# Graph U-net with four residual norms: every U-net layer as one software pipeline over its 49 chunks, and three smaller edits behind it

### Which function is being tuned?

```python
def mp_block(bi, x, src, dst, ew, emask, n_nodes):
    for l in range(2):
        msg = jnp.where(emask[:, None], ew[:, None] * x[src], 0.0)
        agg = jax.ops.segment_sum(msg, dst, num_segments=n_nodes)
        h = jax.nn.relu(jnp.concatenate([x, agg], axis=-1) @ W1[bi, l] + b1[bi, l])
        x = x + h @ W2[bi, l] + b2[bi, l]
    return x, ew
...
x = layernorm(x + unet(x, edge_index, W1, b1, W2, b2, pool_w))      # blocks 0, 1, 2 with a top-k pooling between; 3; 4, 5 on the way up
x = layernorm(x + two_segment_sums(x, edge_index))
x = layernorm(x + relation_net(x, edge_attr_64, W1, b1, W2, b2, edge_index))
x = layernorm(x + normalised_segment_sum(x, edge_weight, src, dst))
```

### What was edited?

Every layer of the U-net becomes one pipeline: in a slot an engine takes the turn of chunk c, the first two matmuls and the relu of chunk c-1, the third matmul and the update of c-2, and the turned sums of c-3. The pipeline's first body and last body stand alone, five run as a loop. The tables `CH_A`, `CH_B`, `CH_C` place a late dense chunk's 16 matmuls (first and second of each step) at three places of slots 0 to 6; slot 7 is gone. Block 1's dense chunks are lagged by one and two. GpSimd's program of the layers stays as it was. Apart from the U-net, ATTR's sums are stored to both wide tables where a DMA copied one to the other, the sums behind L1B take their factors from a ring of seven buffers where they had three, and a wait for the dense stores moved ahead of the first of them.

```diff
-        RING = {0: "dense", 2: "dense", 4: "dense", S_L1A: "norm", S_R1: None, S_R2: "wide", S_FIN: "norm"}
+        RING = {0: "dense", 2: "dense", 4: "dense", S_L1A: "norm", S_R1: "dense", S_R2: "wide", S_FIN: "norm"}
...
+        def stored(S, kk):
+            if isinstance(S, int) and S >= S_ATTR:
+                return S * BODIES + (kk * 2 if S == S_ATTR else kk + BODIES)
+            return S * BODIES + kk
...
-            act.wait_ge(tab_out[u], 16 * (S * BODIES + kk))
+            act.wait_ge(tab_out[u], 16 * stored(S, kk))
...
-            act.dma_start(table[cols(kk, u), :].rearrange("(t p) f -> p t f", p=P), SAT[:, u, :, :]).then_inc(tab_out[u], 16)
+            for to in (table if isinstance(table, tuple) else (table,)):
+                act.dma_start(to[cols(kk, u), :].rearrange("(t p) f -> p t f", p=P), SAT[:, u, :, :]).then_inc(tab_out[u], 16)
...
+        def by_slot(places, eng, b, m, first=None, second=None):
+            def stage(kk, u, c):
+                if u in places:
+                    which, s = places[u]
+                    part = first if which == 1 else second
+                    if part is not None:
+                        for h in chains(b):
+                            part(eng, b, m, kk, h, s)
+            return 0, stage
+        CH_A = {0: (1, 0), 1: (1, 1), 2: (2, 2), 3: (2, 3), 4: (2, 4), 5: (2, 5), 6: (2, 6)}
+        CH_B = {1: (2, 1), 6: (1, 7)}
+        CH_C = {0: (2, 0), 1: (1, 2), 2: (1, 3), 3: (1, 4), 4: (1, 5), 5: (1, 6), 6: (2, 7)}
...
-        def pipeline(eng, bodies, *stages):
+        def pipeline(eng, bodies, *stages, peeled=2):
...
-            apart = 2 if any(lag for lag, _ in stages) else 1
+            apart = peeled if any(lag for lag, _ in stages) else 1
...
+                    if stages is not None:
+                        pipeline(eng, BODIES, *stages(b, m, fused[m], first, scored), peeled=1)
+                        continue
...
+            def stages(b, m, fused, first, scored):
+                def rows(kk, u, c):
                     own_rows(sp, 2 * b + m + 1, kk, u, TAB[m], 1)
                     if late(b):
                         if u in (0, 1) and u in chains(b):
...
                             chain_sp(sp, b, m, kk, u - 5)
                     elif not first:
                         dense_sp(sp, b, m, kk, u, scored)
...
+                return [(0, rows)] + ([(2, lambda kk, u, c: sums_sp(sp, sums_behind(b, m), kk, u))] if fused else [])
...
-            sp.dma_start(TABW[1][:, C:2 * C], TABW[0][:, C:2 * C]).then_inc(attrs_copied, 16)
-            sp.dma_start(TABW[1][EP:EP + ZEROS, 0:C], TABW[0][EP:EP + ZEROS, 0:C]).then_inc(attrs_copied, 16)
+            sp.dma_start(TABW[1][EP:EP + ZEROS, :], TABW[0][EP:EP + ZEROS, :]).then_inc(zeros_copied, 16)
...
+            def kept_rows(kk, u, c):
+                if isinstance(c, int) and c == 0:
+                    for h in range(2):
+                        hold(sp, dx_out[h], CH_OUT + 16 * CH_BODIES[h])
+                sums_sp(sp, sums(S_R1), kk, u)
+            pipeline(sp, BODIES, (0, lambda kk, u, c: own_rows(sp, G_L1B, kk, u, TAB[1], 1)), (3, kept_rows))
...
+                copied = (0, lambda kk, u, c: layer_act_0(act, L, kk, u))
+                relu = (1, lambda kk, u, c: layer_act_1(act, L, kk, u))
+                summed = [(3, lambda kk, u, c: sums_act(act, sums_behind(b, m), kk, u, TAB[1 - m]))] if fused else []
                 if late(b):
...
+                    def stored_chain(kk, u, c):
+                        if u == UN - 1:
+                            for h in chains(b):
+                                chain_store(act, b, m, kk, h)
+                    return [by_slot(CH_A, act, b, m, first=chain_act), relu, by_slot(CH_B, act, b, m, first=chain_act), copied,
+                            *summed, by_slot(CH_C, act, b, m, first=chain_act), (2, stored_chain)]
+                scores = [(3, lambda kk, u, c: edge_scores_act(act, b, kk, u))] if scored and m == 1 else []
+                if first:
+                    return [*scores, relu, copied, *summed]
+                def dense_out(kk, u, c):
+                    dense_store(act, b, m, kk, u)
+                    dense_scores_act(act, b, m, kk, u)
+                return [(1, lambda kk, u, c: dense_act(act, b, m, kk, u, 0)), (2, lambda kk, u, c: dense_act(act, b, m, kk, u, 1)),
+                        *scores, relu, copied, *summed, (2, dense_out)]
...
-            carried("ATTR", S_ATTR, TABW[0][:, C:2 * C], FACI)
+            carried("ATTR", S_ATTR, tuple(t[:, C:2 * C] for t in TABW), FACI)
...
+                turns = (0, lambda kk, u, c: turn(pe, L + 1, kk, u))
+                one = (1, lambda kk, u, c: layer_pe_1(pe, L, kk, u))
+                two = (2, lambda kk, u, c: layer_pe_2(pe, L, kk, u, b if scored and m == 1 else None))
+                summed = [(3, lambda kk, u, c: sums_pe(pe, sums_behind(b, m), kk, u))] if fused else []
...
+                    a, b_, c_ = (by_slot(places, pe, b, m, chain_pe_1, chain_pe_2) for places in (CH_A, CH_B, CH_C))
+                    return [one, a, two, b_, turns, *summed, c_]
+                scores = [(3, lambda kk, u, c: edge_scores_pe(pe, b, kk, u))] if scored and m == 1 else []
+                if first:
+                    return [*scores, one, two, turns, *summed]
+                return [(1, lambda kk, u, c: dense_pe_1(pe, b, m, kk, u, 0)), (2, lambda kk, u, c: dense_pe_1(pe, b, m, kk, u, 1)),
+                        *scores, one, (1, lambda kk, u, c: dense_pe_2(pe, b, m, kk, u, 0, scored)),
+                        (2, lambda kk, u, c: dense_pe_2(pe, b, m, kk, u, 1, scored)), two, turns, *summed,
+                        (2, lambda kk, u, c: dense_scores_pe(pe, b, m, kk, u))]
...
+                update = (2, lambda kk, u, c: layer_dve(v, L, kk, u))
+                summed = [(2, lambda kk, u, c: sums_dve(v, sums_behind(b, m), kk, u, updated=(x_updated, L * ECH)))] if fused else []
                 if late(b):
...
+                    def begun(kk, u, c):
+                        if u == 0:
+                            for h in chains(b)[1:]:
+                                chain_begin(v, b, m, kk, h)
+                    def next_begun(kk, u, c):
+                        final = isinstance(b, int) and b == BLOCKS - 1 and m == 1 and isinstance(kk, int) and kk == BODIES - 1
+                        if u == UN - 1 and not final:
+                            chain_begin(v, b, m, kk + 1, 0)
+                    a, b_, c_ = (by_slot(places, v, b, m, second=chain_dve) for places in (CH_A, CH_B, CH_C))
+                    return [(0, begun), a, update, b_, *summed, c_, (0, next_begun)]
+                if first:
+                    return [update, *summed]
+                return [(1, lambda kk, u, c: dense_dve(v, b, m, kk, u, 0)), (2, lambda kk, u, c: dense_dve(v, b, m, kk, u, 1)),
+                        (0, lambda kk, u, c: dense_dve_0(v, b, m, kk, u)), update, *summed]
```

More of the change, by code:

```diff
@@ L219, in build @@
             "f_in", "f1_ready", "f1_relu", "f2_ready", "f2_relu", "f_both"))
-        lk_free, attrs_copied = sem("lk_free"), sem("attrs_copied")
+        lk_free, zeros_copied = sem("lk_free"), sem("zeros_copied")
         scattered = ring_sems("scattered")
@@ L365, in sums_act @@
             act.wait_ge(a_copied, j + 1)
-            act.dma_start(table[cols(kk, u), :].rearrange("(t p) f -> p t f", p=P), SAT[:, u, :, :]).then_inc(tab_out[u], 16)
+            for to in (table if isinstance(table, tuple) else (table,)):
+                act.dma_start(to[cols(kk, u), :].rearrange("(t p) f -> p t f", p=P), SAT[:, u, :, :]).then_inc(tab_out[u], 16)
         def table_done(eng, S):
             for u in range(UN):
-                hold(eng, tab_out[u], (S + 1) * (16 * BODIES))
+                hold(eng, tab_out[u], 16 * stored(S, BODIES))
         def stage_indices(pool, G, kk, w, specs):
@@ L776, in build, with unet @@
         block = ctx.enter_context(nc.Block())
-        def unet(eng, summed, layer_start, begin, body, top_k, bars, settle=None):
+        def unet(eng, summed, layer_start, begin, body, top_k, bars, settle=None, stages=None):
             def layers(b, fused, first=False, scored=False):
@@ L957, in _ @@
             barrier(sp, 3)
-            def body(b, m, kk, fused, first, scored, ahead):
-                for u in range(UN):
+            def stages(b, m, fused, first, scored):
+                def rows(kk, u, c):
                     own_rows(sp, 2 * b + m + 1, kk, u, TAB[m], 1)
@@ L968, in body @@
                         dense_sp(sp, b, m, kk, u, scored)
-                    if fused:
-                        sums_sp(sp, sums_behind(b, m), kk, u)
+                return [(0, rows)] + ([(2, lambda kk, u, c: sums_sp(sp, sums_behind(b, m), kk, u))] if fused else [])
             def top_k(n):
@@ L1013, in summed_sp @@
                     chain_weights(sp)
-            unet(sp, summed_sp, layer_start, lambda b: None, body, top_k, 4)
```

(43 more changed lines are left out.)

### What did one profiled run look like?

One profiled execution on the slowest core, in us unless ns is written; L12 is line 12 of the kernel. 1 busy time (PEld: TensorE's weight loads), 2 busy tenths in 40 slices (PEclk: granted clock), 3 DMA queues, 4 the chain that ended last, 5 costly groups with the idle time before them and its releaser, 6 DMA issues.

```text
span 8918.6 us, 127519 instructions
## 1 busy us (share of the span) xinstructions
PE 6711.8 (75%) x23020; PEld 3251.0 (36%) x23020; DVE 4570.9 (51%) x7133; ACT 3109.9 (35%) x6766; POOL 4429.6 (50%) x5110
## 2 busy tenths in 40 slices
PE   5677757733999714999999889988699557767973
PEld 1222223212333212444334333434444443345752
DVE  6623343146543376667567566644666442046652
ACT  0033322211434302444444444433334234335740
POOL 0177747712544103555666766764260547722556
PEclk9999978966999856999999999999799769987985
DMA  0144433205554206445446455433344434344531
GB/s 22 40 138 133 137 95 84 46 15 158 162 152 115 78 0 158 111 125 141 117 122 153 114 126 145 116 86 78 95 106 108 117 101 131 101 125 152 180 117 40
DMA packets 1469557, 967.31 MB, mean 108 GB/s; under 512 B 1042924, under 2 KB 1170518, under 8 KB 1469184
## 3 DMA queue, kind: packets, MB, share of 16 engines
q1 hardware_dynamic: 792472, 560.64, 22.4%
q10 hardware_dynamic: 551498, 270.96, 10.4%
q0 software_dynamic: 125440, 134.09, 8.0%
HBM read 680.27 MB, written 292.73 MB: 109 GB/s over the span
## 4 chain that ended last, share of the span: by engine, by line
PE 51%; issue 15%; POOL 13%; DVE 10%; DMA 3%; SPq 3%; ACT 3%; ACTq 1%; DVEq 1%; POOLq 1%
POOL SCR L391 9%; PE pDY L587 6%; PE pY L433 6%; PE pH L424 6%; PE pDH L576 5%; PE pH L425 5%; PE pGA L406 3%; PE pA L348 2%; PE pSC L576 2%; POOL LKR L391 2%; PE pSE L587 2%; DVE SA L328 2%; POOL out L1149 1%; DMA SCR<-sums 1%; PE pDY L488 1%
## 5 line engine op out<-in xcount | busy, mean ns | idle before, releaser
L391 POOL DMA_INDIRECT SCR<-sums,IST x2744 | 2803.9, 1022 | 1539.3 <-issue 1374.9
L378 POOL COPY IST<-SUMI 128x4 int32 (+1 forms) x784 | 209.5, 267 | 1667.4 <-SPq L230 637.7
L595 DVE SCALAR_TENSOR_TENSOR SCR<-pDY,SCR 128x512 f32<-128x512 f32 x560 | 420.2, 750 | 1035.3 <-PE pDY L587 1028.6
L406 PE MATMUL pGA<-IDENT,SCR 128*128 128x128 f32 x2940 | 500.6, 298 | 427.2 <-DMA SCR<-sums 176.2
L348 PE MATMUL pA<-IDENT,SA 64*128 64x64 f32 x3528 | 452.0, 257 | 438.1 <-DVE SA L328 254.5
L450 DVE SCALAR_TENSOR_TENSOR X<-pY,WED,X 128x512 f32 (+1 forms) x588 | 440.1, 749 | 553.8 <-PE pY L433 553.7
L439 ACT ACTIVATE sGA<-pGA 128x512 f32<-128x512 f32 x588 | 350.7, 596 | 1037.1 <-PE pGA L406 977.8
L406 PEld LDWEIGHTS pGA<-IDENT,SCR 128*128 128x128 f32 x2940 | 383.0, 153 | 793.6 <-issue 786.8
L576 PE MATMUL pDH<-SCR 128*128 128x512 f32 x1120 | 633.5, 648 | 46.0 <-DVE SCR L570 36.3
L433 PE MATMUL pY<-sH,WED 128*128 128x512 f32 x1176 | 641.8, 628 | 29.0 <-ACT sH L445 25.8
L424 PE MATMUL pH<-X,WED 128*128 (+1 forms) x1176 | 640.4, 627 | 28.6 <-ACT sGA L439 27.1
(11 more groups left out here) (277 smaller groups left out, 11640.5 us busy)
## 6 DMA issues: line engine op xcount, KB each, us to landing
SCR<-edge_factors SPq DMA_DIRECT2D x980, 128.0 KB
SCR<-dense_and_x_cols SPq DMA_DIRECT2D x394, 256.0 KB, 2.8
dense_and_x_cols<-SCR ACTq DMA_DIRECT2D x392, 256.0 KB, 2.7
sums<-SAT ACTq DMA_DIRECT2D x735, 128.0 KB
SCR<-sums SPq DMA_DIRECT2D x735, 128.0 KB
SCR<-dense_factors SPq DMA_DIRECT2D x396, 128.0 KB, 3.1
SCR<-sums,IST POOLq DMA_INDIRECT x2744
SK<-keep_row SPq DMA_DIRECT2D x588, 64.0 KB
```

What stands on the lines that cost most here:

```text
L391: pool.indirect_dma_start(dest(u, t), None, table, bass.IndirectOffsetOnAxis(IST[:, u, n, t:t + 1], 0)).then_inc(rows_in[u], 16)
L406: ins = nc.tensor.transpose(pGA[:, t * P:(t + 1) * P], GA[:, u, t, :, :].rearrange("p g f -> p (g f)"), IDENT[:, :])
L595: nc.vector.scalar_tensor_tensor(out=COUT[:, h, :] if last else CX[:, h, :], in0=PDY[h][:, :], scalar=CW[:, s, 2 * P + 1:2 * P + 2], in1=C ...
```

### How long did it take before?

| what | value |
|---|---|
| median time | 8922.78 us |
| profiled execution: its own time / its span | 8920.3 / 8918.6 us |
| TensorE busy / VectorE / ScalarE / GpSimd | 75% / 51% / 35% / 50% |
| mean granted TensorE clock | 0.879 of full speed |
| chain that ended last: TensorE / issue / GpSimd / VectorE | 51% / 15% / 13% / 10% |

### What happened to the run time?

Faster: a run takes 3.1% less time than it did.

The changed kernel takes 8650.62 us (median of four, 8644.78 to 8656.69) against 8926.96 us before (median of four, 8917.6 to 8937.56): a ratio of 0.969, 95% interval 0.9673 to 0.9707, or 276 us less. The forecast was 8630 us, range 8510 to 8760.

The account below looks back on a forecast made before the run. TensorE was taken to pace the late layers, gathers layer 1 once overlapped, and own-row waits L1B. Savings of 105 + 15 + 55 + 90 + 28 = 293 us gave 8630 us, range 8510 to 8760.

Parts of the forecast that it names:

- L1B: Sums stage behind the U-net: seven buffers end SyncE's wait, 7.4 to 5.6 us per chunk, about 90 us; with copy 118.
- The copy's price: At L1B's start: the 28.7 us copy between the wide tables goes too, counted as 28 us saved.
- Layer 1: U-net layer without dense work: with chunks overlapped, GpSimd's gathers (5.05 us per chunk) bind, not TensorE (6.15); about 45 us saved.
- layer 0: U-net layer without dense work: with chunks overlapped the gathers bind; 10 us saved.
- Blocks 3 to 5: Late layers: removing the slot without an edge chunk saves 2.5 us per body after 1 us given back, 105 over 42 bodies.
- Block 1 and block 2: U-net blocks: 15 us saved in block 1; nothing in block 2, whose two chains fill the boundary already.
- The strongest way to slower: Ten layers from block 1: coupled in-order queues wait 1.0 us more per slot, 490 us lost, about 9120 us; slower 0.04.

### Why the total was near and the late layers were not

The change took 276 us off, and four parts of it account for that. With the three-buffer factors put back alone the kernel lost 92.8 us, with the copy 25.9, with the old late layers (blocks 2 to 5) 77.4, with the old early layers (blocks 0 and 1) 78.6, together 274.7 us. No one cause carries the result: 156 us come from the U-net's pipelines, 119 us from two small edits for the stage L1B, a plain sum behind the U-net.

That the total came near the forecast sum of 293 us is luck in part. By the traces, whose two spans differ by 263.8 us, blocks 3 to 5 gave 41.8 us less than forecast, and blocks 1 and 2 gave 23.7 us more.

**L1B (forecast 118 us, 113 by the traces): the mechanism right, and the size.** The forecast said that SyncE's loads of a chunk's destination sums, its own rows, stand behind the factor loads, which wait for a scan two chunks back, and that seven buffers take that wait away. Before, 43 turns waited 137.7 us for own rows; after, none in the steady part, and the turns come every 5.13 us on average instead of 7.01, which is 90 us over the stage, as forecast. With three buffers alone put back it is 7.02 us again. The first turns, on rows gathered ahead, come every 2 to 4 us in either kernel; from the sixth on they come every 7.5 us before and 5.4 after, where the forecast had 7.4 and 5.6. What sets the pace there now is GpSimd: its gathers take 5.7 us per chunk and wait for another engine for 0.6 us in all from 6830 to 7040 us. The copy's price was forecast as the 28.7 us that one turn waited for; 6.4 us of wait stay without the copy, and 25.9 us came back with it.

**Layer 1 (forecast 45 us, 50.0 with the top-k behind it): right; layer 0 (forecast 10 us, 0.4 us lost): wrong.** TensorE's steps, one after the other, gave 6.15 us per chunk, and with chunks overlapped layer 1 takes the gathers' 5.1 us. The two paces on 49 chunks differ by 54 us; the forecast took 45 of it. For the 10 us of layer 0 it had no row: 291.7 us became 292.1. There the gathers were the limit already, as a row of windows of the kernel before shows. Such a row has the stretch and its length in us, then the busy us (and records) of TensorE, its weight loads, VectorE, ScalarE and GpSimd, then TensorE's granted clock, the DMA share and GB/s:

```profile
1340.00:1440.00 100.00, 76.61 (x251) 34.65 (x250) 35.19 (x35) 29.02 (x53) 79.61 (x91) 0.90 0.39 83
```

GpSimd's 91 instructions, five per chunk, are 5.5 us per chunk, and so were the distances of TensorE's chunks, 5.51 us on average before and 5.50 after.

**Blocks 3 to 5 (forecast 105 us, 63.2): the mechanism right, the size wrong.** From block 2 on, a dense chunk's chain of 16 matmuls rides along with the edge chunks of a body, and before the change a body had a slot for it without an edge chunk. The forecast removed this slot and gave back 1 us per body for places where a matmul needs a result of the same slot: from 43.9 to 41.4 us for each of 42 bodies. The bodies below are medians of the distance between like matmuls seven chunks apart.
- Even layers (6, 8, 10, counted from 0, two to a block) came out at 41.3 us, from 43.6 to 44.0.
- Odd layers 7 and 9 came out at 42.8 us, from 44.5 and 44.3. This is the step that failed: one price for both kinds of layer. In an odd layer VectorE multiplies each chunk by the next layer's factors, 0.69 us, and this stands in program order ahead of the chain's update that TensorE waits for, twice per body. With the multiply cut to eight columns, the two long slots fell by 0.52 us each, as much as the instruction lost, and layer 7 went from 316.7 to 309.7 us.
- The last layer, with no sums behind it, had shorter bodies before the change too, and saved 1.1 us per body, from 40.4 to 39.3.
- Seven bodies each, these are 79 us. But only six of a layer's seven body ends lie between its first chunk and its last, and there the six layers became 67.3 us shorter. At the seventh the old form's slot was followed by the wait for the next layer's rows, so that there was little to win. The timeline of TensorE before the change, between layers 6 and 7:

```profile
4584.30 1.12 PE L587 MATMUL pDY<-sDH,SCR 128*128 128x512 f32 x2 [1.49 <-ACT sDH L582]
...
4597.78 1.09 PE L406 MATMUL pGA<-IDENT,SCR 128*128 128x128 f32 x4 [11.97 <-DMA SCR<-sums,IST]
```

- A net 4.1 us was lost at the layers' ends and starts, which leaves the 63.2: from the first matmul of a layer's last chunk to the first of the next layer it was 22.8 to 23.3 us and is 24.0 to 25.9. For these the forecast had nothing. The same place after the change:

```profile
4473.32 1.02 PE L431 MATMUL pH<-X,WED 128*128 128x512 f32 x2
...
4476.99 1.10 PE L440 MATMUL pY<-sH,WED 128*128 128x512 f32 x2 [0.54 <-DVE X L457]
4479.18 0.48 PE L348 MATMUL pA<-IDENT,SA 64*128 64x64 f32 x4 [1.09 <-DVE SA L328]
4482.00 0.66 PE L348 MATMUL pA<-IDENT,SA 64*128 64x64 f32 x4 [2.34 <-DVE SA L328]
...
4494.69 1.08 PE L413 MATMUL pGA<-IDENT,SCR 128*128 128x128 f32 x4 [9.83 <-DMA SCR<-sums,IST]
```

The next layer's first turn needs gathered rows, and these the whole table, so at a layer's end the last chunks' steps run out with nothing beside them (0.54, 1.09 and 2.34 us of waits), and the wait for gathered rows that follows is there in either form, 11.97 us before and 9.83 after. That the seventh body end and this running out make up what the bodies leave open is read from the traces; no run tested it by itself.

**Block 1 and block 2 (forecast 15 and 0 us, 29.9 and 8.8): too low.** The forecast took block 2's body ends as filled and gave no working for block 1. In block 1 no slot became shorter, 7.98 us in its first layer and 8.74 in its second; what went is the longer way over a body's end, 59.8 to 55.9 us per body and 63.5 to 61.2. Of the first layer's 24.5 us between its first chunk and its last, 8.5 were lost again at its start and end. In block 2 a body went from 54.3 us to 52.8 and 53.2, so its ends were not quite filled.

**The strongest way to slower** (1.0 us more of wait in every slot from block 1 on) did not come about: in the seven slots of a body of block 4 TensorE waits 0.37 us once, and in one of layer 7, twice, 1.8 us together.

For the gain the forecast went by distances between starts and not by TensorE's busy share. The row of windows shows why, in layer 8 (the first of block 4) before the change, from 5020 to 5120 us:

```profile
5020.00:5120.00 100.00, 95.20 (x301) 41.13 (x299) 62.11 (x73) 47.31 (x115) 80.38 (x93) 1.00 0.50 115
```

and after from 5000 to 5100 us:

```profile
5000.00:5100.00 100.00, 99.26 (x318) 45.18 (x317) 65.83 (x79) 47.24 (x121) 60.31 (x69) 1.00 0.48 114
```

At 95.2% busy there still were 5.6% more records to be had in the same 100 us. The Trainium skill's page "Trainium Kernel Development and Optimization", section Performance Expectations, says that matmul busy time is a bad metric for the distance to the limit, because matmuls are pipelined; these rows agree, since the durations shown (1.02 us) overlap at distances of 0.86 us. Distances from start to start over one whole body gave the gain per body.

### What carries over to other kernels?

Price a software pipeline by the distance between like instructions over one whole body, and price the result for each kind of body that the table runs in: an engine's program order decides which foreign work stands inside a loop between two engines, and here one multiply of 0.69 us stood in it twice. Look for a queue's waits on a buffer ring as well as for its busy time: two edits outside the pipeline, four more buffers and a second store in place of a copy, gave 119 of 276 us. And count only the body ends that lie inside the work, here six of seven per layer, and reckon an extra cost per pipeline for its end and start, here 1.0 to 2.6 us between two layers of blocks 3 to 5 and 8.5 us in block 1's first, before splitting work into many short ones.

### What did the runs show of the hardware?

What one use of VectorE's order gained, another paid: with the chain's work moved ahead of the scan in all late layers, blocks 3 to 5 gained 19.8 us and block 2 lost 27.8, where the sums now stood ahead of the second chain's begin. The new order in blocks 3 to 5 alone was not run.

Between two layers TensorE's granted clock falls to its lower level, and the first matmuls of the next layer take twice as long. Between layers 6 and 7 of the changed kernel it was 1.00 from 4474 to 4479 us, 0.55 from 4479 to 4483, while the engine waited 1.09 and 2.34 us for the last sums, and 0.50 in the 9.83 us of idle time and after it. The timeline there:

```profile
4495.57 1.91 PE L594 MATMUL pDY<-sDH,SCR 128*128 128x512 f32 x2
4497.28 1.91 PE L431 MATMUL pH<-X,WED 128*128 128x512 f32 x2
4498.98 1.48 PE L432 MATMUL pH<-sGA,WED 128*128 128x512 f32 x2
```

and the granted clock (the figure behind the busy times) in windows before, there and some us later:

```profile
4479.00:4483.00 4.00, 1.35 (x9) 1.05 (x10) 2.63 (x4) 1.23 (x6) 0.00 (x0) 0.55 0.55 154
...
4495.60:4499.00 3.40, 3.40 (x6) 1.28 (x6) 0.75 (x1) 0.60 (x1) 2.77 (x3) 0.50 0.60 139
...
4505.00:4508.00 3.00, 3.00 (x8) 1.33 (x7) 0.19 (x1) 0.69 (x1) 2.53 (x4) 1.00 0.12 25
```

At 0.50, that is 1.2 GHz, starts are 1.71 us apart; at 1.00, 2.4 GHz, 0.86 us. Both kernels pay this at every layer's start: in the first 10 us from a layer's first turn the mean granted clock was 0.61 to 0.85 before the change and 0.70 to 0.84 after.
